# Norm and transposes of the second layer made inside layer 0, with router logits taken first and most of x loaded later

**Profiler page.** How to read it: one execution, slowest core, us unless ns; L and a number is a source line. 1 busy time by engine, 2 the same in 40 slices (tenths; PEclk the granted TensorE clock), 3 DMA queues, 4 the chain that set the end, 5 groups by cost and what they waited for, 6 DMA issues and landing times. The chain is left out here.

```text
span 1330.9 us, 28168 instructions
## 1 busy us (share of the span) xinstructions
PE 1221.6 (92%) x8562; PEld 1123.5 (84%) x8563; DVE 946.1 (71%) x2482; ACT 690.5 (52%) x2069; POOL 497.1 (37%) x469
## 2 busy tenths in 40 slices
PE   4999999999966699999999699999999999999994
PEld 3999999999964478999999588888888888888884
DVE  5455455555436987766666568888888888888888
ACT  3676667666634373444444245555554555555544
POOL 5111111111123327666666234444444344443432
PEclk8899999999977798999999989999999999999998
DMA  8423442355019105555557631111111111111112
GB/s 260 85 44 58 89 80 43 53 87 87 1 41 398 68 1 156 174 171 169 170 168 156 149 109 48 49 48 48 47 47 42 46 47 33 47 46 47 32 32 71
DMA packets 81736, 118.06 MB, mean 89 GB/s; under 512 B 11008, under 2 KB 64896, under 8 KB 81664
## 3 DMA queue, kind: packets, MB, share of 16 engines
q1 hardware_dynamic: 65776, 77.39, 21.0%
q0 software_dynamic: 13824, 37.77, 11.5%
q10 hardware_dynamic: 2064, 2.10, 0.4%
HBM read 81.56 MB, written 35.65 MB: 88 GB/s over the span
## 5 line engine op out<-in xcount | busy, mean ns | idle before, releaser
L1410 POOL DMA_INDIRECT yg<-y_scratch,slots x128 | 133.9, 1046 | 320.6 <-DVE mix L1578 206.1
L1511 ACT ACTIVATE e<-psS,negmax 128x256 f32<-128x256 f32 x256 | 118.3, 474 | 234.4 <-DVE negmax L1587 234.4
L1193 POOL DMA_INDIRECT xg<-xn_scratch,ids x160 | 156.1, 976 | 94.7 <-PE psXr L1205 75.5
L1214 PE MATMUL psGr<-xT,wgu 128*128 128x128 f32 x1280 | 171.5, 277 | 1.6 <-ACT xT L1234 1.2
L1214 PEld LDWEIGHTS psGr<-xT,wgu 128*128 128x128 f32 x1280 | 156.9, 193 | 3.4 <-issue 1.4
L657 POOL TENSOR_TENSOR hlo<-hid,hhi 128x256 fp32r<-128x256 f32 x64 | 47.2, 738 | 273.3 <-ACT hhi L438 273.3
L1587 DVE TENSOR_REDUCE negmax<-psS 128x2 f32<-128x512 f32 x128 | 88.6, 692 | 47.6 <-PE psS L694 46.0
L421 ACT ACTIVATE e<-e,negmax 128x128 f32<-128x128 f32 x128 | 51.3, 401 | 121.7 <-DVE negmax L540 121.4
L1562 DVE SCALAR_TENSOR_TENSOR s<-psO,csum,s 128x256 f32<-128x256 f32 x256 | 106.2, 477 | 2.3
L1546 DVE SCALAR_TENSOR_TENSOR probs<-e,rden,probs_first 128x256 f32<-128x256 f32 x128 | 88.6, 733 | 22.2 <-ACT probs_first L1516 21.8
L1223 PE MATMUL psDr<-expert_w,hid_r 128*128 x320 | 96.0, 382 | 0.4 <-DVE hid_r L1270 0.4
(11 more groups left out here) (296 smaller groups left out, 4132.7 us busy)
## 6 DMA issues: line engine op xcount, KB each, us to landing
y_scratch<-y SPq DMA_DIRECT2D x160, 128.0 KB, 1.8
expert_w<-in_experts SPq DMA_DIRECT2D x4, 3072.0 KB, 24.4
raw_head<-in_heads SPq DMA_DIRECT2D x16, 512.0 KB, 3.3
qst<-qk_scratch SPq DMA_DIRECT2D x42, 128.0 KB, 4.4
kst<-qk_scratch SPq DMA_DIRECT2D x42, 128.0 KB, 4.5
qk_scratch<-qch SPq DMA_DIRECT2D x8, 512.0 KB, 2.9
qk_scratch<-kch SPq DMA_DIRECT2D x8, 512.0 KB, 6.5
xg<-xn_scratch,ids POOLq DMA_INDIRECT x160, 3.0
```

Of the source, the lines that this page charges most:

```text
L1193: pool.indirect_dma_start(xg[:, q], None, routed["xn_dram"], bass.IndirectOffsetOnAxis(ap=ids[:, n:n + 1], axis=0)).then_inc(gathered[q], 16)
L1214: m = pe.matmul(psG[b.k % 2][:, P * j:P * (j + 1)], wgu[:, b.k % 2, 256 * c + P * j:256 * c + P * (j + 1)], xT[:, b.k % 2, c * P:(c + 1) * ...
L1410: pool.indirect_dma_start(yg[:, q], None, routed["y_dram"], bass.IndirectOffsetOnAxis(ap=routed["slots"][:, s.head, 2 * s.g + j:2 * s.g + ...
L1511: m = act.activation(e[:, c], psS[b][:, 256 * i:256 * i + 256], ACT.Exp, bias=negmax[:, c:c + 1], accum_out=den[:, c:c + 1])
```

**Starting point.**

| what | value |
| --- | --- |
| median of 3 runs | 1329.55 us (1329.31 to 1331.3) |
| profiled execution: its own time, its span | 1332.69 us, 1330.9 us |
| granted TensorE clock, mean of the span | 0.949 |
| PE busy | 1221.6 us (92%) |
| DVE busy | 946.1 us (71%) |
| ACT busy | 690.5 us (52%) |
| POOL busy | 497.1 us (37%) |

**Computes.**

```python
def _layernorm(x, axis=-1, eps=1e-05):
    m = jnp.mean(x, axis=axis, keepdims=True)
    v = jnp.var(x, axis=axis, keepdims=True)
    return (x - m) / jnp.sqrt(v + eps)
...
    x = L0_attn_x                                  # (8, 256, 256)
    xn = _layernorm(x, axis=-1)
    s = _L0_attn_ref(xn, ...)                      # causal softmax attention, 16 heads of 16
    g = _silu(_L0_ffn_ref(xn, ...))                # silu(x W1) * (x W3), Walsh-Hadamard over 1024, W2
    x = x + s * g
    xn = _layernorm(x, axis=-1)
    s = _L1_attn_ref(xn, ...)                      # softmax attention, 16 heads of 128
    g = _silu(_L1_ffn_ref(xn, ...))                # router: 32 experts, 4 of 8 groups, top 8; shared experts
    x = x + s * g
    return x
...
            logits = x.astype(jnp.float32) @ router_w.astype(jnp.float32)
            scores = jax.nn.sigmoid(logits)
```

**Patch.** The second layer's norm is computed for one batch at a time in layer 0, after that batch's residual has been stored: statistics at step 11 on VectorE, the power at step 12 on GpSimd, the normalised x written over x at step 14. So seven batches are normalised within the loop. Their transposes, hi and lo parts are made in the drain (at steps 0, 1, 3, 5 and 9), in PSUM banks that are free there. In the second layer only the last batch is left to normalise, transpose and split, and two of the four groups of logits are issued ahead of it. The router's weights are loaded and split in the prologue; the shared experts' weights are rounded after all scores. In the prologue x is loaded in three parts: batch 0, batch 1 ahead of the feed-forward weights, and the other 12 tiles behind the DMAs that stack q and k of batch 0. The lo part of k is computed ahead of the second fold of the down weights, and TensorE's wait for the lo parts of the down weights moves from the prologue's end to the first transpose of probabilities. In the drain, the last down product comes after that step's transpose and value product. Buffers are placed so that the arrays of the transposed x lie clear of those of layer 0 that are still in use.

```diff
-def layer0(nc, ctx, t, x2, x2_dram, w, args):
+def layer0(nc, ctx, t, x2, x2_dram, w, args, qst, raw_up, x1hi, x1lo):
...
+    stats1 = sb("stats1", [P, 2, 6])
+    mv1 = sb("mv1", [P, 2, 2])
+    veps1 = sb("veps1", [P, 2])
+    rstd1 = sb("rstd1", [P, 2])
+    rw = sb("rw", [P, 2, 32])
...
-        raw_up = only_at_first.enter_context(nc.sbuf_tensor("raw_up", [P, 4, 1024], F32))
         raw_dn = only_at_first.enter_context(nc.sbuf_tensor("raw_dn", [P, 8, 256], F32))
-    qst1, kst1 = sb("qst1", [P, 2, 8, S], F32R), sb("kst1", [P, 8, S], F32R)
-    qst, kst = [sb("qst0", [P, 2, 8, S], F32R), qst1], [sb("kst0", [P, 8, S], F32R), kst1]
+    kst = [sb("kst1", [P, 8, S], F32R), sb("kst0", [P, 8, S], F32R)][::-1]
...
+    X1_AT = {0: (0,), 1: (1,), 3: (2,), 5: (3, 4), 9: (5, 6)}
+    x1_bank = lambda k: (psS[0], psS[1], psG)[k % 3]
+    x1_pair = lambda z, k: z[:, :, S * k:S * (k + 1)]
...
+            sp.dma_start(rw[:], args["router_w"].rearrange("(c p) e -> p c e", p=P)).then_inc(had_in, 16)
+            sp.dma_start(x2[:, 2:4], tiles(args["x"])[:, 2:4]).then_inc(had_in, 16)
             for z in range(2):
                 sp.dma_start(raw_up[:, :, columns(z)], args["upT"].rearrange("a (c p) n -> p (a c) n", p=P)[:, :, columns(z)]).then_inc(up_in[z], 16)
-            sp.dma_start(x2[:, 2:16], tiles(args["x"])[:, 2:16]).then_inc(x_in, 16)
             restack(a)
+            sp.dma_start(x2[:, 4:16], tiles(args["x"])[:, 4:16]).then_inc(x_in, 16)
...
+            if is_first(b) and h == 0:
+                pe.wait_ge(wlo_ok, LO_DVE["dn"] + 3)
...
+        def x1_turn(k):
+            pe.wait_ge(x1n_ok, k + 1)
+            wait(pe, x1lo_ok, k - 2)
+            if k == 0:
+                pe.wait_ge(max_ok, 16 * NB)
+            if k == 2:
+                pe.wait_ge(hid_ok, 8 * NB)
+            for c in range(2):
+                for i in range(2):
+                    m = pe.transpose(x1_bank(k)[:, c * S + i * P:c * S + (i + 1) * P], x2[:, 2 * k + i, c * P:(c + 1) * P], t["ident"][:])
+            m.then_inc(x1T_ok, 1)
...
             pe.wait_ge(folded, 6)
-            pe.wait_ge(had_in, 32)
+            pe.wait_ge(had_in, HAD_PARTS * 16)
             for i in range(4):
                 mm(psW[i][:], had[:], flat(fold[0][:, 2 * i:2 * i + 2]), start=True, stop=True).then_inc(rotated, 1)
-            pe.wait_ge(wlo_ok, LO_DVE["dn"] + 3)
-
         def step(h, b, a, before):
             if b is not None:
                 scores(b, h)
                 if h % 2 == 0:
                     up(b, h // 2)
-            if h % 2 == 1:
+            if h % 2 == 1 and b is not None:
...
+            if h == 1 and b is None:
+                down(before, NJ - 1)
             if before is not None and h == 4:
                 ctx_turn(before)
             if before is not None and h == 8:
@@ -395,6 +420,9 @@
                 proj_qk(a, (4, 6).index(h))
             if a is not None and h == 10:
                 proj_v(a, before)
+            if b is None:
+                for k in X1_AT.get(h, ()):
+                    x1_turn(k)
...
+        def x1_hi(k):
+            act.wait_ge(x1T_ok, k + 1)
+            act.activation(x1_pair(x1hi, k), halves(x1_bank(k)), ACT.Copy).then_inc(x1hi_ok, 1)
...
+            qk_lo(a, 0)
             fold_halves(0)
-            qk_lo(a, 0)
+            qk_lo(a, 1)
             fold_halves(1)
-            qk_lo(a, 1)
             fold_halves(2)
...
-        def next_stats(b):
+        def x1_stats(b):
 
             dve.wait_ge(x2_ok, b.n + 1)
             dve.sem_inc(wait_done, 1)
-            dst = t["stats1"][:].rearrange("p (b t) s -> p b (t s)", t=2)
-            dst = dst[:, b.n] if isinstance(b.n, int) else dst[:, bass.ds(b.n, 1)].rearrange("p o s -> p (o s)")
             for i in range(2):
-                m = dve.bn_stats(dst[:, 6 * i:6 * i + 6], of_batch(x2, b)[:, D * i:D * (i + 1)])
+                m = dve.bn_stats(stats1[:, i], of_batch(x2, b)[:, D * i:D * (i + 1)])
+            m.then_inc(ln1_ok, 1)
+            dve.wait_ge(ln1_ok, 3 * b.n + 1)
+            dve.sem_inc(wait_done, 1)
+            for i in range(2):
+                m = dve.bn_aggr(mv1[:, i], stats1[:, i])
+            m.then_inc(ln1_ok, 1)
+            dve.wait_ge(ln1_ok, 3 * b.n + 2)
+            dve.tensor_scalar(veps1[:], mv1[:, :, 1], EPS, None, ALU.add).then_inc(ln1_ok, 1)
+
+        def x1_norm(b):
+            dve.wait_ge(rstd1_ok, b.n + 1)
+            dve.sem_inc(wait_done, 1)
+            dve.wait_ge(x2_stored, 16 * b.n + 16)
+            dve.sem_inc(wait_done, 1)
+            for i in range(2):
+                x = of_batch(x2, b)[:, D * i:D * (i + 1)]
+                m = dve.tensor_scalar(x, x, mv1[:, i, 0:1], rstd1[:, i:i + 1], ALU.subtract, ALU.mult)
+            m.then_inc(x1n_ok, 1)
+
+        def x1_lo(k):
+            dve.wait_ge(x1hi_ok, k + 1)
+            dve.tensor_tensor(x1_pair(x1lo, k), halves(x1_bank(k)), x1_pair(x1hi, k).bitcast(F32), ALU.subtract).then_inc(x1lo_ok, 1)
...
-                next_stats(before)
+                x1_stats(before)
+            if b is not None and before is not None and h == 14:
+                x1_norm(before)
+            if b is None:
+                for k in X1_AT.get(h, ()):
+                    x1_lo(k)
...
+        def deviation1(b):
+            pool.wait_ge(ln1_ok, 3 * b.n + 3)
+            pool.tensor_tensor(rstd1[:], veps1[:], t["neg_half"][:, 0:2], ALU.pow).then_inc(rstd1_ok, 1)
...
+                deviation1(before)
...
+            pool.wait_ge(had_in, HAD_PARTS * 16)
+            pool.tensor_copy(t["rw_hi"][:], rw[:]).then_inc(half_ok, 1)
+            pool.wait_ge(half_ok, 2)
+            pool.tensor_tensor(t["rw_lo"][:], rw[:], t["rw_hi"][:].bitcast(F32), ALU.subtract)
...
-        pool.wait_ge(veps_ok, 1)
-        pool.tensor_tensor(rstd[:], veps[:], t["neg_half"][:], ALU.pow).then_inc(rstd_ok, 1)
-        pool.wait_ge(const_in, 144)
-        pool.tensor_copy(rw_hi[:], rw[:]).then_inc(prep_ok, 1)
-        pool.wait_ge(prep_ok, 1)
-        pool.tensor_tensor(rw_lo[:], rw[:], rw_hi[:].bitcast(F32), ALU.subtract).then_inc(prep_ok, 1)
+        pool.wait_ge(ln_ok, 3 * LAST + 3)
+        pool.tensor_tensor(rstd[:], veps[:], t["neg_half"][:, 0:2], ALU.pow).then_inc(rstd_ok, 1)
+        pool.wait_ge(const_in, 128)
...
-        for k in range(NT // 2):
-            pe.wait_ge(xn_ok, 2 * k + 2)
-            wait(pe, xlo_ok, k - 3)
-            for c in range(2):
-                for i in range(2):
-                    m = pe.transpose(psX[k % 4][:, c * 256 + i * P:c * 256 + (i + 1) * P], xn[:, 2 * k + i, c * P:(c + 1) * P], t["ident"][:])
-            m.then_inc(xT_ok, 1)
-            if k == 1:
-                pe.wait_ge(prep_ok, 2)
-            if k % 2 == 1 and k >= 3:
-                logits(k // 2 - 1)
-            if k == 6:
-                turn_scores(0)
+        logits(0)
+        logits(1)
+        pe.wait_ge(xn_ok, LAST + 1)
+        for c in range(2):
+            for i in range(2):
+                m = pe.transpose(psX[0][:, c * 256 + i * P:c * 256 + (i + 1) * P], xn[:, last_tiles[i], c * P:(c + 1) * P], t["ident"][:])
+        m.then_inc(xT_ok, 1)
+        turn_scores(0)
+        logits(2)
         turn_scores(1)
...
-        for k in range(NT // 2):
-            act.wait_ge(xT_ok, k + 1)
-            act.activation(pair(xhi, k), psX[k % 4][:].rearrange("p (c s) -> p c s", c=2), ACT.Copy).then_inc(xhi_ok, 1)
-            if k == 0:
-                act.wait_ge(sraw_in, 16)
-                act.activation(sw_hi[:], sw_raw, ACT.Copy).then_inc(swhi_ok, 1)
-            if k % 2 == 1 and k >= 5:
-                scores(k // 2 - 2)
+        scores(0)
+        scores(1)
+        act.wait_ge(xT_ok, LAST + 1)
+        act.activation(pair(xhi, LAST), psX[0][:].rearrange("p (c s) -> p c s", c=2), ACT.Copy).then_inc(xhi_ok, 1)
         scores(2)
-        act.wait_ge(xn_ok, NT)
+        act.wait_ge(xn_ok, LAST + 1)
         act.dma_start(routed["xn_dram"].rearrange("(i p) d -> p i d", p=P), xn[:]).then_inc(xn_stored, 16)
         scores(3)
+        act.wait_ge(sraw_in, 16)
+        act.activation(sw_hi[:], sw_raw, ACT.Copy).then_inc(swhi_ok, 1)
...
-        for i in (NT - 2, NT - 1):
-            m = dve.bn_stats(stats[:, i], x2[:, i])
-        m.then_inc(stats_ok, 1)
-        dve.wait_ge(stats_ok, 1)
-        for i in range(NT):
+        for i in range(2):
+            m = dve.bn_stats(stats[:, i], x2[:, last_tiles[i]])
+        m.then_inc(ln_ok, 1)
+        dve.wait_ge(ln_ok, 3 * LAST + 1)
+        for i in range(2):
             m = dve.bn_aggr(mv[:, i], stats[:, i])
-        m.then_inc(stats_ok, 1)
-        dve.wait_ge(stats_ok, 2)
-        dve.tensor_scalar(veps[:], mv[:, :, 1], EPS, None, ALU.add).then_inc(veps_ok, 1)
-        dve.wait_ge(rstd_ok, 1)
+        m.then_inc(ln_ok, 1)
+        dve.wait_ge(ln_ok, 3 * LAST + 2)
+        dve.tensor_scalar(veps[:], mv[:, :, 1], EPS, None, ALU.add).then_inc(ln_ok, 1)
+        dve.wait_ge(rstd_ok, LAST + 1)
```

(82 more changed lines are left out.)

13 lines of the change are left out of this document (7 added, 6 removed).

**After the run.** The kernel now needs 1.6% less time.

| | kernel before | changed kernel |
| --- | --- | --- |
| median | 1330.42 us (4 runs) | 1309.05 us (4 runs, 1307.8 to 1309.99) |
| ratio | | 0.9835, 95% interval 0.9822 to 0.9847 |
| span of the profiled execution | 1330.9 us | 1308.1 us |
| mean granted clock | 0.949 | 0.961 |
| PE / DVE / ACT / POOL busy | 1221.6 / 946.1 / 690.5 / 497.1 us | 1214.0 / 950.8 / 690.4 / 497.2 us |

A forecast was written before the change was run, and what follows sets the result against it. TensorE, busy 48.00 of 48.00 us in the loop, was left full while its waits at the start and after layer 0 were shortened: 4.5 + 16 - 2 = 18.5 us less, so 1311 us, range 1304 to 1319 us.

The forecast's parts named there:

- 4.5 us less at the start: Prologue: with x's load behind the stacks and k's low part earlier, first scores near 28 us, 4.5 us less.
- 2 us more in loop and drain: Layer 0's loop and drain: the added norm mostly hides in VectorE's free time; with added transposes, 2 us charged.
- 16 us less between the last residual of layer 0 and the router's scores: After layer 0: one batch's chain beside two ready groups of logits; scores at about 406, 16 us less.
- about 7 us from the residual to the last batch's low part: Behind the last residual: the chain left for one batch takes about 7 us to its low part.
- The strongest way to the other side: Loop, step 14: norm waits for x's store, stalls TensorE 3 us in seven batches, about 1332 us; slower 0.03.
- The ranking was to move along unchanged: Ranking after the router's scores: a VectorE chain that moves with the scores.
- The shared products ended ahead of the mask, as forecast: Beside the ranking: shared products start about 12 us earlier and should still end ahead of the mask.

**Why the prediction was right, and by which steps it was not.**

The forecast was 1311 us from three terms: 4.5 us less at the start, 2 us more in loop and drain, 16 us less between the last residual of layer 0 and the router's scores. The kernel went from 1330.4 to 1309.05 us. Direction and place of the main term were right and its size was 3 us short; the terms were off by up to 4 us, in part against each other. That the total, 18.5 us forecast and 21.4 measured, came out closer than its parts is in part luck.

**The main cause.** The stretch from the end of the last residual to the copy of the scores fell from 29.8 to 10.7 us, which is 19.1 of the 22.8 us between the profiled executions. It was a chain that went from VectorE (norm) to TensorE (transpose), ScalarE (hi part) and VectorE (lo part), with TensorE busy for 15.37 us of it and VectorE for 14.80; now it runs for one batch of eight, and the rest is done where engines had room. Kernels with parts of the change split it up:

| kernel | the stretch |
| --- | --- |
| before | 29.8 us |
| before, shared weights rounded after the scores | 23.5 us |
| changed, transposes put back | 15.0 us |
| changed | 10.7 us |

That is up to 6.3 us for the moved rounding, 8.5 us for the norms of seven batches with the wide power and aggregation, and 4.3 us for the transposes together with the logits that can then go first. The first of these contains some clock: the stretch ran at 0.64 before and at 0.70 with the rounding moved, and the old code took 28.4 us at 0.70 in another execution, so that 4.9 us are left at equal clocks. The 8.5 us are near the 8.2 us that the norms' instructions take, as they should be on a serial chain; the clock rose too between these two kernels (0.70 to 0.85), and TensorE's busy time in the stretch fell by 1.4 us, so a part of up to about that much may be the clock's. With those logits alone put behind the last transposes the stretch was 14.0 us. The middle step compares two kernels whose starts also differ, but the start does not reach this stretch by much: alone it left the stretch at 28.4 us.

**The step that was mis-sized: 16 us for this stretch.** It measured 19.1. The forecast took the old stretch whole from the trace and reckoned the new one at about 13.6 us (residual done at 392.4, scores at 406); it was 10.7. The first half of that was right: about 7 us from the residual to the last batch's low part, 7.2 measured (387.11 to 394.36). Too long was what follows it, 6.6 us in the forecast and 3.5 measured. By the time the low part was done the third group of logits was being made as well, and there were left one group (1.6 us), one sigmoid (0.59) and one turn of scores (0.43) ahead of the copy.

**An item that the forecast did not name.** It filled the old stretch with norms, transposes and logits and passed over one that stands in the same diff, the rounding of the shared experts' weights on ScalarE. As it subtracted from the whole measured stretch, this did not make its sum wrong, but its account of what the stretch was made of. In the kernel before, that engine stood until 403.39 for their load and worked for 1.48 us, with the second pair's transposes ready; GpSimd's 3.43 us for their lo part then held two norm instructions for 2.85 us that take 0.73 when alone. Moving only this rounding made the kernel before faster by 5.1 us (ratio 0.9962, 0.9950 to 0.9974).

**The clock was not the main cause.** The granted clock between last scores and copy rose together with the gain (0.62 and 0.64 before, 0.90 and 0.84 changed). With the transposes taken out of the drain its clock was 0.71, yet the stretch behind it ran at 0.85 and took 15.0 us. What the clock is worth shows where the code of the stretch is the same: the new one took 10.7 us at 0.84 and 9.4 us at 1.00 in two other kernels' executions, the old one 29.8 us at 0.64 and 28.4 us at 0.70. That is 1.3 to 1.4 us each time, against 19.1.

**The drain: the moved transposes were not always free.** In the two executions compared it took as long with them as without (16.8 and 16.9 us from the last scores to the end of the residual). Over four executions each it was 16.8 to 20.1 us with them and 15.8 to 16.9 us without. The same drain took 16.8 us at a clock of 0.90 and 20.1 us at 0.66.

**The start: 4.5 us forecast, 4.9 measured at the first scores, 3.3 of them kept at the second batch.** The mechanism held. With x ahead of the stacks again the first stack was issued at 24.40 in place of 20.22 and the first scores came at 31.84 in place of 27.55. The new start alone, on the kernel before, brought 6.1 us (4.0 to 8.4), and putting back only the load of x cost about 2.1 us. How much of the start is kept, single traces settle only roughly: the old start reached the second batch at 75.07 and 73.40 in two executions, the new one at 70.79 to 71.91 in five. The clock has a part in that spread, as it stayed at 0.50 until about 42 us in the first of these executions and until about 35 us in the second.

What was given back shows in the rows. The weights' low parts on VectorE took 6.59 us in place of 2.28, because GpSimd's 4.75 us for its own half began 0.3 us ahead of them, and the first row maxima had to wait until 30.12. The Trainium skill (SBUF — State Buffer, "SBUF: two separate sides") says that whichever of such a pair starts first holds the shared port for its whole instruction; the rows of both orders agree. The order turned because VectorE came to its half 0.7 us later than before (21.21 in place of 20.52), its folds of the down weights now standing behind the low part of q (first instruction at 13.07 in place of 12.51). Then GpSimd cleared a buffer for q from 29.98 on, for 3.51 us, beside two VectorE instructions that took 1.68 and 1.46 us in place of 0.17 and 0.42. In the kernel with the new start alone GpSimd does not round the router's weights (2.30 us) ahead of this; its clearing was over in time, and the second row maxima came at 32.86, not at 33.92.

**The loop: 2 us charged, about 2 us gained.** One norm per batch (0.73 us for its two tiles) hid in the 1.3 us for which VectorE next waited for TensorE, and left 0.6 us of it; with a second one no wait was left, TensorE stood for ScalarE's copies of the transposed probabilities in its turn, and the last scores came 4.0 us later. So the slack is used up. The strongest way to the other side, a norm that waits for the store of x and stalls TensorE by 3 us per batch, did not happen: in the middle batches the norm ran with no wait ahead of it. From the second batch's first scores to the last the loop was 2.0 us shorter than before (298.6 us against 300.5). The part that is not waiting is spread evenly: the same head step takes 4.10 us against 4.18, another 2.65 against 2.66, a batch 43.00 against 43.39. Every kernel that was made from the changed one has this, also the one without transposes in the drain, and none that was made from the kernel before. What causes it stays open; the placement of buffers differs between the two families, and that was not tried alone.

**The ranking was to move along unchanged and gave back 1.7 us.** The lead was 24.4 us at the copy of the scores and 22.7 at the token ids. The rounding's lo part on GpSimd now falls on the ranking, where a minimum that takes 0.42 us took 3.64; another that takes 0.43 took 1.37 beside GpSimd's work for the shared products. Three later ones that had run beside GpSimd before (2.31, 2.17 and 2.19 us) ran alone (1.22 or 1.23 each), which made up for 3.0 us. The shared products ended ahead of the mask, as forecast: TensorE waited for the mask for 4.2 us, after 9.2 us before.

Added up, in the profiled executions: 3.3 us in start and first batch, 2.0 in the loop, 0.1 in the drain, 19.0 in the stretch behind it and 0.1 after the ids, less 1.7 in the ranking: 22.8 us.

**What to carry to other kernels.**

Look at the serial stretches between full stages, and ask for each item in them whether its inputs were ready during the full stage and whether the engine that makes it had room there; then measure the room at that very step, since it is used up at once (1.3 us here: one norm of 0.73 us was free, the second cost 4.0 of its 5.1 us). Price every item that a diff moves, also those that look like housekeeping: a weight rounding that waited for its load in the middle of a chain was a quarter to a third of the gain in its stretch. Where two engines hold each other up, a reordering that brings one of them 0.7 us later to its half can turn their order round and take back a part of what it brought. And before a difference in one stretch is explained, look at the same code in other kernels' executions: the same drain differed by 3.3 us here.

**What the runs showed that I had not expected.**

- Two elementwise subtractions on VectorE and GpSimd, started within 0.3 us of each other, took 2.28 and 6.57 us with VectorE first, and 6.59 and 4.75 us with GpSimd first. The pair is finished 0.6 us later in the second order, but VectorE, which has the urgent work, is free 5.0 us later.
- The power of two columns on GpSimd took 0.70 us, that of 16 columns 2.91 us; with the columns in one instruction, nothing of the chain behind it could start before.
- The granted clock in one and the same drain was 0.90 in one execution and 0.66 in another, with 3.3 us between them (16.8 and 20.1 us). It fell at about 381 us in the one and at 374.5 in the other, each time after short waits of TensorE, with the same work before it.
